# Query preparation moved into the attention block in parts, and feed-forward inputs loaded in the last attention turns

### What does this kernel compute?

```python
q = _ln((x @ Wq + bq).reshape(b, s1, H, HD), qn_w, qn_b)            # x: (32, 56, 256), layer-normed
k = _ln(kv[..., :HD], kn_w, kn_b)                                   # y: (32, 1500, 128)
ctx = _attn(qT, k.transpose(0, 2, 1, 3), v.transpose(0, 2, 1, 3))   # 16 heads of 16
ctx = ctx + DCA_WEIGHT * ctx_dca                                    # the last 16 rows
x = x + (ctx @ Wo + bo)
h = _layernorm(x)
out = shared_expert(h) * sigmoid(h @ Wse) + routed_experts(h, top4(softmax(h @ Wr)))
x = x + out
```

### Which lines change?

The block of the query preparation is removed. Its work is done in the attention block by `QueryParts`, in seven parts of two token tiles: ten steps, each with one of the ten first key units and up to five units of queries (T: turn of the normed tokens; P: projection; B: turn of the normed heads; M0 and M1: the two bases), in four banks of PSUM that the scores use later. Tokens and query weights are loaded through ScalarE's queue, key weights through SyncE's. The per-head scaling moves to GpSimd, the layer-norm statistics to VectorE's batch-norm instructions. Buffers of the attention are lent to the preparation. The attention loop then starts at iteration -1. `qt` and `y` live for the whole kernel: behind their last use in attention, the projection weights, the bias, the routing weights and the tokens are loaded into them, and GpSimd adds the bias in the last iteration. The second layer norm goes in four parts, its last step on ScalarE, and the routing of a part follows the turn of the next. Some buffers of the routed experts move into `h`, `y` and `ctxT`.

The diff, cut to its core; the functions called `prepare` are those of TensorE, ScalarE, GpSimd and VectorE, in this order:

```diff
-            project_queries(env, shared)
             attention(env, shared)
...
+class QueryParts:
+    N = NT // 2
+    STEPS = N + 3
...
+        self.units = []
+        for s in range(self.STEPS):
+            for name, p in (("T", s), ("M0", s - 3), ("M1", s - 3), ("P", s - 1), ("B", s - 2)):
+                if 0 <= p < self.N:
+                    self.units.append((name, p))
...
+        FIRST_KEYS = ((-3, 0, 0), (-3, 0, 1), (-3, 0, 2), (-3, 1, 0), (-2, 1, 1), (-2, 1, 2),
+                      (-2, 0, 0), (-2, 0, 1), (-2, 0, 2), (-2, 1, 0))
+        VAR_STEP = 6
...
+            sp.wait_ge(y_turned, B)
...
+            sp.wait_ge(q_ready, 2 * B)
+            sp.dma_start(env.x, a["x"].rearrange("b s d -> (b s) d").rearrange("(n p) d -> p n d", p=128)).then_inc(env.x_loaded, 16)
...
+            def prepare(s):
+                b, g, c = FIRST_KEYS[s]
+                if s == VAR_STEP:
+                    unit_var(At(-2))
+                unit_k(At(b), g, c)
+                if qp.has(s):
+                    pe.wait_ge(x_normed, s + 1)
+                    turn_part("T", s, qp.pairs[s])
+                if qp.has(s - 3):
+                    for md in range(2):
+                        queries_part(s - 3, md)
+                if qp.has(s - 1):
+                    project_part(s - 1)
+                if s == 1:
+                    place_value_bias()
+                if qp.has(s - 2):
+                    pe.wait_ge(q_normed, s - 1)
+                    turn_part("B", s - 2, qp.x[:, 2 * (s - 2):2 * (s - 1)].rearrange("p n d -> p (n d)"))
+
             def iteration(it, early=True, keys=True, scores=True, context=True, before=True):
...
+            key_weights()
+            for s in range(qp.STEPS):
+                prepare(s)
+            for bank in range(qp.BANKS):
+                pe.wait_ge(q_free[bank], qp.uses(bank))
+            pe.wait_ge(b_copied, 1)
+            pe.wait_ge(values_loaded, 16 * N_VALUES_LOADED)
+            for b in range(-1, B):
+                iteration(At(b), early=b < B - 3, keys=b < B - 2, scores=b < B - 1, context=b >= 0, before=b >= 1)
...
+            x_rows = a["x"].rearrange("b s d -> (b s) d").rearrange("(n p) d -> p n d", p=128)
+            for i, (n0, n1) in enumerate(X_LOADS):
+                act.dma_start(qp.x[:, n0:n1], x_rows[:, n0:n1]).then_inc(x_loaded[i], 16)
...
+            def prepare(s):
+                b, g, c = FIRST_KEYS[s]
...
+                if qp.has(s - 1):
+                    wait_taken(act, "P", s - 1)
+                    act.activation(qp.squares[s - 1].rearrange("p (n d) -> p n d", n=2), qp.x[:, 2 * (s - 1):2 * s], ACT.Square).then_inc(q_squared, 1)
...
+                    ps, free = take_bank("B", s - 2)
+                    if s == 2:
+                        act.wait_ge(w_ready, 1)
+                    act.activation(qp.pairs[s - 2], ps, ACT.Identity, scale=qp.ln_cols[:, 6:7], bias=qp.ln_cols[:, 7:8]).then_inc(free, 1)
+                if qp.has(s - 1):
+                    rows = slice(2 * (s - 1), 2 * s)
+                    act.wait_ge(q_var, s)
+                    act.activation(qp.rstd_q[:, rows], qp.var_q[:, rows], ACT.Ln).then_inc(q_ln, 1)
...
+            def add_bias(k):
+                n0, n1 = sh.X_PARTS[k]
+                pool.wait_ge(env.wo_loaded, sh.WO_LOADS)
+                pool.wait_ge(env.x_loaded, sh.X_LOADS)
+                pool.tensor_tensor(env.x[:, n0:n1], env.x[:, n0:n1], env.bo.unsqueeze(1).broadcast_to([128, n1 - n0, D]),
...
+            def prepare(s):
+                b, g, c = FIRST_KEYS[s]
+                if s == VAR_STEP:
+                    square_r0(At(0))
+                squares(At(b), g, c)
+                if qp.has(s - 1):
+                    pool.wait_ge(q_rstd, s)
+                    rows = slice(2 * (s - 1), 2 * s)
+                    values = qp.x[:, rows].rearrange("p n (h d) -> p (n h) d", d=HD)
+                    pool.tensor_tensor(values, values, qp.rstd_q[:, rows].rearrange("p n h -> p (n h)").unsqueeze(2).broadcast_to([128, 2 * H, HD]),
+                                       ALU.mult).then_inc(q_normed, 1)
+                if s == qp.STEPS - 1:
+                    queries(At(0))
...
+                if s == VAR_STEP:
+                    variances(At(-2))
+                if qp.has(s - 1):
+                    rows = slice(2 * (s - 1), 2 * s)
+                    dve.wait_ge(q_squared, s)
+                    chain(dve.tensor_reduce(qp.tmp_q[:, rows].rearrange("p n h -> p (n h)"),
+                                            qp.squares[s - 1].rearrange("p (h d) -> p h d", d=HD), AX.X, ALU.add))
+                    dve.tensor_scalar(qp.var_q[:, rows], qp.tmp_q[:, rows], 1.0 / HD, EPS_ATTN, ALU.mult, ALU.add).then_inc(q_var, 1)
+                    dve.wait_ge(q_r0, s)
+                    newton_square_root(qp.rstd_q[:, rows], qp.tmp_q[:, rows], qp.var_q[:, rows]).then_inc(q_rstd, 1)
...
+            norm_part(0)
+            norm_part(1)
+            turn_y(At(0))
+            query_weights()
+            for p in range(2, qp.N):
+                norm_part(p)
+            for s in range(qp.STEPS):
+                prepare(s)
+            normalise(At(0), 0)
...
-        HALVES = ((0, 8), (8, NT))
+        PARTS = ((0, 4), (4, 8), (8, 12), (12, NT))
+
+        def part_ps(k):
+            n0, n1 = PARTS[k]
...
-            pe.wait_ge(wo_loaded, 8 * 16)
-
-            for n in range(NT):
-                o = (wide if n < 8 else rest)[:, (n % 8) * D:(n % 8 + 1) * D]
-                for c in range(2):
-                    m = pe.matmul(o, env.ctxT[:, c, n * 128:(n + 1) * 128], wo[:, c], start=(c == 0), stop=(c == 1))
-                if n in (7, NT - 1):
-                    m.then_inc(proj_done, 1)
-            for k, (n0, n1) in enumerate(HALVES):
+            pe.wait_ge(env.wo_loaded, AttentionShared.WO_LOADS)
+            for k, (n0, n1) in enumerate(PARTS):
+                for n in range(n0, n1):
+                    for c in range(2):
+                        m = pe.matmul(part_ps(k)[:, (n - n0) * D:(n - n0 + 1) * D], env.ctxT[:, c, n * 128:(n + 1) * 128], wo[:, c],
+                                      start=(c == 0), stop=(c == 1))
+                m.then_inc(proj_done, 1)
+
+            def turn(k):
+                n0, n1 = PARTS[k]
                 pe.wait_ge(h_ready, k + 1)
                 for c in range(2):
                     for n in range(n0, n1):
                         at = (c * (n1 - n0) + n - n0) * 128
-                        m = pe.transpose((wide, rest)[k][:, at:at + 128], h[:, n, c * 128:(c + 1) * 128], ident[:])
+                        m = pe.transpose(part_ps(k)[:, at:at + 128], h[:, n, c * 128:(c + 1) * 128], ident[:])
                 m.then_inc(turned, 1)
-            pe.wait_ge(loaded, 7 * 16)
-            for k, (n0, n1) in enumerate(HALVES):
+
+            def route(k):
                 pe.wait_ge(hT_ready, k + 1)
-                for n in range(n0, n1):
+                for n in range(*PARTS[k]):
                     for c in range(2):
                         m = pe.matmul(rest[:, 1536 + n * (E + 1):1536 + (n + 1) * (E + 1)], hT[:, c, n * 128:(n + 1) * 128],
                                       w_route[:, c], start=(c == 0), stop=(c == 1))
+                return m
+
+            turn(0)
+            for k in range(1, len(PARTS)):
+                turn(k)
+                route(k - 1)
+            m = route(len(PARTS) - 1)
             m.then_inc(routed, 1)
+            pe.wait_ge(loaded, 4 * 16)
...
+            def normalise(k):
+                act.wait_ge(normal_ready, k + 1)
+                for n in range(*PARTS[k]):
+                    ins = act.activation(h[:, n], x[:, n], ACT.Identity, scale=rstd[:, n:n + 1], bias=shift[:, n:n + 1])
+                ins.then_inc(h_ready, 1)
+
+            def take_turned(k):
+                n0, n1 = PARTS[k]
                 act.wait_ge(turned, k + 1)
-                act.activation(hT[:, :, n0 * 128:n1 * 128], (wide, rest)[k][:, 0:(n1 - n0) * D].rearrange("p (c t) -> p c t", c=2),
-                               ACT.Copy).then_inc(hT_ready, 1)
+                act.activation(hT[:, :, n0 * 128:n1 * 128], part_ps(k).rearrange("p (c t) -> p c t", c=2), ACT.Copy).then_inc(hT_ready, 1)
+
+            rstd_start(0)
+            for k in range(len(PARTS)):
+                normalise(k)
+                if k + 1 < len(PARTS):
+                    rstd_start(k + 1)
+                take_turned(k)
...
+                dve.scalar_tensor_tensor(out=shift[:, n0:n1], in0=moments[:, n0:n1, 0], scalar=-1.0, in1=r, op0=ALU.mult,
+                                         op1=ALU.mult).then_inc(normal_ready, 1)
+
+            dve.wait_ge(env.wo_loaded, AttentionShared.WO_LOADS)
+            dve.wait_ge(env.bias_added, len(AttentionShared.X_PARTS))
+            for k in range(len(PARTS)):
+                statistics(k)
+                newton(k)
```

(216 more changed lines are left out.)

404 lines of the change are left out of this document (121 added, 283 removed).

### Where does the old version spend its time?

How to read it: one execution, slowest core, us unless ns; L and a number is a source line. 1 busy time by engine, 2 the same in 40 slices (tenths; PEclk the granted TensorE clock), 3 DMA queues, 4 the chain that set the end, 5 groups by cost and what they waited for, 6 DMA issues and landing times. The chain is left out here.

```text
span 1505.0 us, 65303 instructions
## 1 busy us (share of the span) xinstructions
PE 1374.8 (91%) x29999; PEld 927.9 (62%) x29999; DVE 856.4 (57%) x1328; ACT 713.9 (47%) x1049; POOL 502.0 (33%) x665
## 2 busy tenths in 40 slices
PE   1556999999999999999999999999999867999868
PEld 1511576666667667676766666767666655457427
DVE  5332666676766666766666676766666405511421
ACT  1221466656656666665666666656665421210013
POOL 0013344444544444445444444544443104000000
PEclk9775999999999999999999999999999977999989
DMA  5012333333333333333433433333322029000441
GB/s 104 0 30 58 79 67 79 88 66 65 67 79 71 67 83 83 66 65 70 80 67 71 90 73 65 65 78 73 68 67 59 3 81 248 25 1 0 120 116 50
DMA packets 250353, 104.86 MB, mean 70 GB/s; under 512 B 210208, under 2 KB 241760, under 8 KB 250080
## 3 DMA queue, kind: packets, MB, share of 16 engines
q1 hardware_dynamic: 247242, 98.52, 29.6%
q10 hardware_dynamic: 2838, 2.16, 0.5%
HBM read 95.73 MB, written 4.91 MB: 67 GB/s over the span
## 5 line engine op out<-in xcount | busy, mean ns | idle before, releaser
L712 ACT ACTIVATE a_pt<-score 128x896 f32<-128x896 f32 x384 | 352.3, 918 | 249.9 <-PE score L612 128.3
L612 PE MATMUL score<-a_q_max,a_kT 32*128 32x112 f32 x6144 | 441.0, 281 | 5.1 <-ACT a_pt L712 5.0
L593 PE MATMUL wide<-a_kT,a_q_cur 32*112 32x512 f32 (+1 forms) x1536 | 420.4, 623 | 14.8 <-DVE a_kT L862 7.6
L873 DVE TENSOR_REDUCE a_m_part<-wide 112x2 f32<-112x1024 f32 x256 | 312.6, 1221 | 180.9 <-PE wide L593 176.9
L612 PEld LDWEIGHTS score<-a_q_max,a_kT 32*128 32x128 f32 x6144 | 372.9, 186 | 6.9 <-ACT a_pt L712 6.9
L785 POOL TENSOR_TENSOR a_sq<-kc 128x512 f32<-128x512 f32 x192 | 216.8, 1129 | 446.0 <-ACT kc L726 373.4
L667 PE MATMUL acc<-a_pt,a_v 128*32 128x56 f32 x12288 | 233.2, 216 | 1.5 <-issue 1.4
L593 PEld LDWEIGHTS wide<-a_kT,a_q_cur 32*112 32x112 f32 x1536 | 105.7, 171 | 188.4 <-issue 157.5
L556 PE MATMUL key<-a_yT,wk 128*32 128x512 f32 (+1 forms) x1536 | 203.6, 600 | 16.6 <-DVE a_yT L907 9.7
L875 DVE TENSOR_REDUCE a_m_part<-wide 112x2 f32<-112x920 f32 x128 | 142.6, 1114 | 123.2 <-PE wide L602 123.2
L667 PEld LDWEIGHTS acc<-a_pt,a_v 128*32 128x32 f32 x12288 | 175.1, 110 | 45.6 <-issue 2.2
(11 more groups left out here) (234 smaller groups left out, 1607.3 us busy)
## 6 DMA issues: line engine op xcount, KB each, us to landing
a_r_wide<-a_r_rows SPq DMA_DIRECT2D x256, 175.8 KB
y<-in_ctx_dram SPq DMA_DIRECT2D x128, 184.0 KB
w_up<-in_Wg_dram SPq DMA_DIRECT2D x12, 352.0 KB
w_up<-in_Wu_dram SPq DMA_DIRECT2D x12, 352.0 KB
w_down<-in_Wd_dram SPq DMA_DIRECT2D x12, 352.0 KB
a_r_rows<-a_r SPq DMA_DIRECT2D x96, 23.2 KB, 2.0
y<-in_ctx_dram SPq DMA_DIRECT2D x128, 1.5 KB
y<-in_ctx_dram SPq DMA_DIRECT2D x128, 2.0 KB
```

Of the source, the lines that this page charges most:

```text
L593: m = pe.matmul(ps[0:PR, j % 2, 0:w], q_cur[n.par][r, g, :], kT[n.par][g][r, c * BANK:c * BANK + w], start=True, stop=True)
L612: m = pe.matmul(score[:, j % 2, k * PR:(k + 1) * PR], kT[it.par][g][r, t * 128:(t + 1) * 128], q_max[g][r, 0, :], start=True, stop=(t < KT ...
L712: act.activation(pt[e % 2][:].rearrange("p j k q -> p j (k q)"), score[:, :, 0:4 * PR], ACT.Exp).then_inc(probs_done, 1)
L873: ins = dve.tensor_reduce(m_part[g][0:PR, pairs, c], ps[0:PR], AX.X, ALU.max)
```

### How long did it take before?

| | before |
|---|---|
| median of three runs | 1508.6 us (1500.91 to 1510.85) |
| the profiled execution | 1506.87 us, span 1505.0 us |
| mean granted clock of TensorE | 0.958 |
| PE, DVE, ACT, POOL busy | 91%, 57%, 47%, 33% of the span |

### What happened to the run time?

New time over old: 0.9544, so faster.

The changed kernel takes 1441.55 us (1439.79 to 1443.68) and the kernel before 1509.72 us (1500.91 to 1511.64), both medians of four runs on the same chip: ratio 0.9544, 95% interval 0.9518 to 0.957, so 68 us less. The profiled execution took 1443.68 us with a span of 1441.9 us and a mean granted clock of 0.967.

A forecast was written before the change was run, and what follows sets the result against it. The prediction took TensorE's waits on chains of other engines, at the start and at the end of attention, as the time at stake: 1508.6 - 44 - 15, about 1450 us, taken as 1452 us, range 1437 to 1474 us.

The forecast's parts named there:

- The sum at the start: Query and first-key preparation: 59 us of TensorE work plus 10 us, scores beginning at 91 us, 44 us earlier.
- the size of the work: TensorE's interleaved preparation: 36.9 us for queries, 19.3 us for ten key units, about 3 us for variances, together 59 us.
- The waits: Interleaved preparation: 10 us added for the first steps, where a part is alone in its chain, and the last normalisation.
- The sum at the end: Last context store to first expert product: some 30 us with four overlapping parts, 15 us less.
- VectorE's pace: Second layer norm after attention: VectorE's chain, about 5 us for each part, sets the pace.
- the load and the bias leave the path: End of attention: projection no longer waits for token and bias load, counted within the 15 us gain.
- The turns between keep their pace: Attention turns between start and end: claimed unchanged, so no gain or loss was counted there.
- The total: Whole kernel: 1508.6 - 44 - 15, about 1450 us, taken as 1452 us.
- The way to slower: Preparation at half clock takes about 120 us, last turns lose several us each: 1530 us; slower by over 1%, chance 0.02.

### Why was the prediction right in direction and range, and where its terms were off?

**The main cause.** The gain is made before the first score product, which came at 75.6 us instead of 135.3 us, 59.7 of the 63.1 us between the two spans. With the new start alone the kernel took 1450.0 us against 1513.5 us before; with the new end alone 1503.4 us, about 10 us less. Three things make the start short. The parts overlap: with the same units in series a part took about 15 us instead of a step of 5.9 us, at a lower granted clock (0.72 instead of 1.00), and the whole gain at the start was gone (first score product at 145.8 us). The key units fill waits: with them taken out of the steps a step still took 5.9 us, the keys then cost 25 us by themselves, and the first score product came 29.3 us later. And the reciprocal roots make their trip through memory while queries are still prepared: behind the separate keys VectorE waited 9.5 us for it, which is part of those 29.3 us. What the scaling on GpSimd, the batch-norm statistics and the loads through two queues bring was not tested apart; the kernel with the parts in series has all of them, so without the overlap they do not make the gain.

**The sum at the start.** Predicted were 59 us of TensorE work and 10 us of waits, which put the scores 44 us earlier; 59.7 us were measured. The step that failed is the size of the work. TensorE was busy 47.2 us of the 55 us from 20 to 75 us, where 59 us were expected. By an estimate from the starts of the records, the key units make 7.6 us of the difference, the turns 3.7 us and the variances 1.6 us. The key units were taken at 1.93 us each, read from a stretch of the kernel before in which the granted clock was 0.50 (99.65 to 117 us). The last units of the same old start, at a clock of 1.00 and with waits of the same 0.8 us before them, already took 1.06 us:

```profile
110.70 1.93 PE L556 MATMUL key<-a_yT,wk 128*32 128x512 f32 x8 [0.81 <-ACT kc L726]
...
122.75 1.06 PE L556 MATMUL key<-a_yT,wk 128*32 128x512 f32 x8 [0.81 <-ACT kc L726]
```

After the change eight of the ten went at this pace; the first two still took 1.93 us, although the profile shows a clock of 1.00 there as well. The turns were taken at 5.97 us a pass, the length behind a wait of 13 us; both together took about 8.2 us in the steps. The first of the old passes is also shown at 1.00, so the shown clock does not account for all of these lengths, and the rest of the cause stays open. The waits were well judged: 7.8 us of those 55 us, against 10 us. "TensorE: Matmul & The Clock Gate" of the Trainium skill (Part 1, "What's actually happening") says that the throttled state is the default and that activity releases it. The traces agree at the start: the key unit took 1.93 us at 0.50 between the waits of the old start, where the clock rose only behind 4.6 us without a wait (117.3 to 121.9 us), and 1.06 us at 1.00 in the overlapped start. They do not bear it out in the last attention turn of the kernel before, where the clock fell after 19 us in which TensorE was 80% busy.

**The sum at the end.** From the last store to the first expert product 15 us less were predicted, 30 us instead of 44.8 us; measured were 35.4 us, 9.4 us less (11.0 us less than the second profile of the kernel before, with 46.4 us). VectorE's pace was judged well: its parts begin 4.5 us apart, about 5 us were predicted. Missing were the ends of the pipeline. The first part's projection ran at a granted clock of 0.57, and VectorE began 7.2 us after the store. From the start of the last routing (of the last two parts together, 5.17 us at 0.50) to the first expert product nothing else is left to overlap. That the load and the bias leave the path was right: with early loads and two parts the routing began about 5 us sooner after the store than before the change. But in that kernel its 12.00 us at 0.50 (8.00 us at 0.80 before) stood behind everything, the stretch took 43.6 us, and the kernel 1448.1 us. With the loads early, four parts instead of two bring 8.2 us. Four parts with the loads left in the feed-forward block were not run.

**"The turns between keep their pace."** They did: most of the middle turns take 33.0 us in both kernels. From first score to last turn before and after differ by 1.8 us. The last turn was 7.5 us longer after the change than in the profile that the prediction read, at a granted clock of 0.53 instead of 0.88; but the unchanged kernel, profiled again, took 34.0 us for it. So the profile read first was a good one of its kind, with a mean granted clock of 0.958, where seventeen other executions of the same kernel had 0.942 to 0.952. It lay 2.9 us under the median of its kernel, and the profile after the change 2.1 us over its own; this makes up the 5 us by which the difference of the medians, 68 us, exceeds that of the spans, 63 us.

**The total** came out nearer than its terms. The start gave about 16 us more than predicted, the end about 6 us less, and the last turn of this profile took back 7.5 us. That these partly cancel is luck.

**The way to slower** needed half clock during the interleaved preparation. The granted clock is shown at 1.00 from 20 to 75 us. The fear was not empty: with the parts in series the clock did fall, to 0.72 between 60 and 100 us, and the gain went.

### What carries over to other kernels?

A preparation of whole-tile passes can be bound, as here, by the trip of each tile through the other engines: cut it into parts that overlap, and put independent TensorE work between them. Here both were needed, and the independent work was free, as steps with and without it took the same 5.9 us. Before durations from a trace are added up, the granted clock of the stretch that they come from has to be read: a key unit read at 0.50 was 1.8 times as long as the same unit at 1.00, and both stood in the trace that the sum was read from. And before a difference in one stretch is put down to a change, look at that stretch in a second profile of the unchanged kernel.

### What did the runs show of the hardware?

The moment at which TensorE's granted clock fell to 0.50 near the end of a long busy stretch varied from run to run of the same program: in the last turn of the unchanged kernel it fell some 19 us after the mark (the turn of the maximum in the last iteration) in one profile and before the mark in another, which made the turn 25.6 or 34.0 us long. Just after the first score product too, kernels with the same start stayed at 1.00 or fell. Lines from the busy time by stretch of the changed kernel, and of the same with two parts in the second layer norm, whose start is identical:

```profile
75.60:90.00 14.40, 14.40 (x76) 3.92 (x80) 8.82 (x15) 2.29 (x5) 6.71 (x7) 0.54 0.19 40
```

```profile
75.60:90.00 14.40, 13.89 (x154) 5.66 (x156) 11.58 (x20) 4.41 (x9) 7.59 (x8) 1.00 0.32 62
```

From first score to last turn these took 1064.6 and 1056.9 us. In the last turn a difference of up to 8 us is thus no evidence on a change. For the other place it stays open: two of three profiles with the first score product at 75.6 us have the shorter stretch (the second is the new start with the old end, 1057.0 us), and none of the five in which it comes later (1064.3 to 1067.6 us). The rise of the busy share with the lower clock is worth knowing too: in the last turn TensorE is shown 98% busy at 0.55 and 81% at 1.00, after the first score product 100% at 0.54 and 96% at 1.00.
